# Experts in chunks of 320 rows, both layers by high and low parts and interleaved

## The edit

The rows are packed in DRAM without gaps: an expert begins at the running sum of the counts (`row`), and a chunk reads 320 rows from there. An expert with up to 320 rows is one chunk, one with up to 640 two; the chunks of an expert are counted by `passed` and `steps`, and `table` holds each chunk's first row. The rows of a chunk behind its expert's own are computed as well, and are overwritten by the next chunk's store to the same rows.

Both layers now use three products of high and low parts. For the first layer the weights are still stationary, and 320 rows move. In the second the hidden values are stationary in two blocks of 128 rows, and for the remaining 64 rows the high and the low parts lie side by side as one block of 128 columns, so that two matmuls do the work of three; the lower half of that result is added to the upper one by ScalarE and VectorE. TensorE goes through the twelve blocks of hidden units with the second layer four blocks (`LAG`) behind the first. The split of the next expert's first-layer weights is woven into the blocks 4 to 9 of each chunk (`WEAVE`), two slices of 384 elements each, the high part on ScalarE and the low part on VectorE. GpSimd now splits the second-layer weights of expert 0 too, ahead of the scatter, and SyncE loads the rows. Zeros are written to 384 or more rows behind the packed ones at the beginning of the program, instead of to all tiles during the second attention block.

```diff
-TILES = 2 * TT + NE - 1
+WIDTHS = (320,) * NE
+WIDE = max(WIDTHS)
+SUBS = 3
+EVEN = 2
+REST = WIDE - EVEN * P
+LAG = 4
+BANKS = 4
+F_RING = 3
+H_RING = 6
+WEAVE = {4: (0, 1), 5: (2, 3), 6: (4, 5), 7: (6, 7), 8: (8, 9), 9: (10, 11)}
+CHUNKS = 2 * NE
...
         def _(pe):
...
+            def turn(n):
                 pe.wait_ge(x_ld, 16 * n + 16)
+                for sub in range(SUBS):
+                    if sub > 0:
+                        pe.wait_ge(h_f_ok, (n - 1) * HC + sub + 3 * BANKS)
+                    bank = (7, 0, 1)[sub]
+                    for k in range(KT):
+                        last = pe.transpose(ps[:, bank, k * P:(k + 1) * P], xs[:, sub, k * P:(k + 1) * P], ident[:])
+                    last.then_inc(x_mm, 1)
+            def first_layer(j, b, c, width):
+                if c == 0:
+                    pe.wait_ge(x_ok, j * SUBS + SUBS)
+                    pe.wait_ge(w1_ok, j * HC + HC)
+                pe.wait_ge(h_f_ok, j * HC + c + 1)
                 for k in range(KT):
+                    for n, (w, x) in enumerate(((layer1(w1_hi, b), xT_hi), (layer1(w1_hi, b), xT_lo), (layer1(w1_lo, b), xT_hi))):
+                        last = mm(ps[:, c % BANKS, 0:width], w[:, k, c * P:(c + 1) * P], x[:, k, 0:width],
+                                  start=(k == 0 and n == 0), stop=(k == KT - 1 and n == 2))
+                last.then_inc(f_mm, 1)
+            def second_layer(j, b, c, turns, width):
+                if c == 0:
+                    pe.wait_ge(y_free, j + 1)
+                pe.wait_ge(w2_ok[b], turns * HC + c + 1)
+                pe.wait_ge(h_lo_ok, j * HC + c + 1 + F_RING)
+                for sub in range(EVEN):
+                    rows = slice(sub * P, (sub + 1) * P)
+                    for n, (part, w) in enumerate(((h_hi, w2_hi[b]), (h_hi, w2_lo[b]), (h_lo, w2_hi[b]))):
+                        last = mm(ps[:, 4 + sub, 0:C], part(c, rows), w[:, c, :],
+                                  start=(c == 0 and n == 0), stop=(c == HC - 1 and n == 2))
+                if width == WIDE:
+                    for n, w in enumerate((w2_hi[b], w2_lo[b])):
+                        last = mm(ps[:, 4 + EVEN, 0:C], h[:, c % H_RING, EVEN * P:EVEN * P + 2 * REST], w[:, c, :],
+                                  start=(c == 0 and n == 0), stop=(c == HC - 1 and n == 1))
+                last.then_inc(s_mm, 1)
+            def chunk(j, b, turns, width):
+                for c in range(HC + LAG):
+                    if c < HC:
+                        first_layer(j, b, c, width)
+                    if c == HC - 1:
+                        turn(j + 1)
+                    if c >= LAG:
+                        second_layer(j, b, c - LAG, turns, width)
...
-                        for g in range(HGS):
-                            pe.wait_ge(ld_1[b][g * WQ // HGS], pair * 16 + 16)
-                            pe.wait_ge(h_f_ok, j * HGS + g + 1)
-                            for c in range(g * HG, (g + 1) * HG):
-                                for k in range(KT):
-                                    last = mm(ps[:, g, c % HG * P:(c % HG + 1) * P], w1[b][:, k, c * P:(c + 1) * P],
-                                              xT[:, k, :], start=(k == 0), stop=(k == KT - 1))
-                            last.then_inc(h_mm, 1)
-                        turn(j + 1)
-                        pe.wait_ge(y_free, j + 1)
-                        for c in range(HC):
-                            if c % WC == 0:
-                                pe.wait_ge(w2_ok[b], pair * HC + c + WC)
...
         def _(v):
...
+            def low_slice(e, n, waited, again):
+                v.wait_ge(w1_hi_ok, waited)
+                at, b = slice_at(e, n, again), e % 2
+                at = at if again is None else v.snap(at)
+                v.tensor_tensor(w1_lo[b][:, bass.ds(at, SLICE)], w1_raw[b][:, bass.ds(at, SLICE)],
+                                f(w1_hi[b][:, bass.ds(at, SLICE)]), ALU.subtract).then_inc(w1_ok, 1)
...
+            def chunk(j, e, width, again):
+                b = e % 2
+                for c in range(HC):
+                    v.wait_ge(h_f_ok, j * HC + c + 1 + BANKS)
+                    v.tensor_copy(h_hi(c, slice(0, width)), h_f[:, c % F_RING, 0:width]).then_inc(h_hi_ok, 1)
+                    v.wait_ge(h_hi_ok, j * HC + c + 1)
+                    if width == WIDE:
+                        rest = slice(EVEN * P, WIDE)
+                        v.tensor_tensor(h_lo(c, rest), h_f[:, c % F_RING, rest], f(h_hi(c, rest)), ALU.subtract)
+                    even = slice(0, EVEN * P)
+                    v.tensor_tensor(h_lo(c, even), h_f[:, c % F_RING, even], f(h_hi(c, even)), ALU.subtract).then_inc(h_lo_ok, 1)
+                    if e < NE - 1:
+                        for n in WEAVE.get(c, ()):
+                            low_slice(e + 1, n, j * HC + HC + n + 1, again)
+                if e == NE - 1:
+                    v.sem_inc(w1_ok, HC)
+                low_x(j + 1)
+                v.wait_ge(s_mm, j * HC + 2 * HC)
+                v.wait_ge(ld_b[b], 32 * (e // 2 + 1))
+                v.wait_ge(y_st, j * 64 + 128)
+                for sub in range(EVEN):
+                    last = v.tensor_tensor(ysb[:, sub, :], ps[:, 4 + sub, 0:C], b2c[b][:], ALU.add)
+                if width == WIDE:
+                    own(v.tensor_tensor(ysb[0:REST, EVEN, :], ps[0:REST, 4 + EVEN, 0:C], b2c[b][0:REST, :], ALU.add))
+                    v.wait_ge(y_top, j + 1)
+                    last = v.tensor_tensor(ysb[0:REST, EVEN, :], ysb[0:REST, EVEN, :], ytop[0:REST, :], ALU.add)
+                last.then_inc(y_free, 1)
...
         def _(act):
...
+            def chunk(j, e, width, again):
...
+                for c in range(HC):
+                    act.wait_ge(f_mm, j * HC + c + 1 + HC)
+                    act.wait_ge(h_lo_ok, j * HC + c + 1)
+                    act.wait_ge(s_mm, j * HC + c + 1 + HC - H_RING)
+                    act.activation(h_f[:, c % F_RING, 0:width], ps[:, c % BANKS, 0:width], ACT.Relu,
+                                   bias=b1c[b][:, c:c + 1]).then_inc(h_f_ok, 1)
+                    if e < NE - 1:
+                        for n in WEAVE.get(c, ()):
+                            high_slice(e + 1, n, again)
...
+                high_x(j + 1)
```

More of the change, by code:

```diff
@@ L116, in placed @@
             return put, at
-        put, t_end = placed(-(-nc.sbuf_base // 32) * 32)
+        base = -(-nc.sbuf_base // 32) * 32
+        put, _ = placed(base)
+        xnT = put("xnT", [P, KT, N])
+        put, stream_end = placed(base)
+        xT_hi, xT_lo = put("xT_hi", [P, KT, WIDE], F32R), put("xT_lo", [P, KT, WIDE], F32R)
+        xs = put("xs", [P, SUBS, C])
+        put, t_end = placed(base + KT * N * 4)
         r_lo0 = nc.alloc_sbuf_tensor_at("r_lo0", [P, KT, N], F32R, offset=t_end[0])
@@ L123, in build_program @@
         put, first_end = placed(first_start)
-        w2_raw0, w1_0 = put("w2_raw0", [P, HC, C]), put("w1_0", [P, KT, HID])
+        w2_raw0, w1_raw0 = put("w2_raw0", [P, HC, C]), put("w1_raw0", [P, REACH])
         low0, _ = placed(first_start)
-        start = first_end[0]
+        start = first_end[0] - 4 * SLICE
         put, att_end = placed(start)
@@ L190, in build_program @@
         first = put("first", [P, NE, NE])
-        above = put("above", [P, NE, NE])
+        rules = put("rules", [P, sum(RULES.values())])
+        at_rule = dict(zip(RULES, np.cumsum([0, *RULES.values()]).tolist()))
+        bounds, numbers, ahead, minus = (rules[:, at_rule[n]:at_rule[n] + RULES[n]] for n in RULES)
+        passed = put("passed", [P, NE, STEPS])
+        begun = put("begun", [P, CHUNKS + 1, NE + 1])
+        within = put("within", [P, CHUNKS + 1, NE])
+        spot = put("spot", [P, CHUNKS + 1, NE])
         m8 = put("m8", [P, TT])
@@ L311, in piece1, with slice_at, layer1, h_hi @@
         def piece1(w, q):
-            return w[:, :, q * WN:(q + 1) * WN]
+            return w[:, q, :]
         def piece2(w, q):
             return w[:, q * WC:(q + 1) * WC, :]
+        def slice_at(e, n, again):
+            first = 0 if e % 2 == 0 else SLICE
+            other = KT * HID if e % 2 == 0 else 0
+            own_at = first + n * SLICE
+            return own_at if again is None else again * (other - own_at) + own_at
+        def layer1(w, b):
+            return w[b][:, b * SLICE:b * SLICE + KT * HID].rearrange("p (k n) -> p k n", k=KT)
+        def h_hi(c, rows):
+            return h[:, c % H_RING, rows]
+        def h_lo(c, rows):
+            at = 2 * WIDE - EVEN * P if rows.stop <= EVEN * P else WIDE - EVEN * P
+            return h[:, c % H_RING, at + rows.start:at + rows.stop]
         def store_quarter(eng, L, b, g, tile, r):
@@ L321, in store_quarter, with load_first, load_second @@
                           osb[b][r * HD:(r + 1) * HD, :]).then_inc(st_o[L][b], 16)
[L323 to L334, removed]
+        def load_first(eng, e, b, q):
```

(204 more changed lines are left out.)

140 lines of the change are left out of this document (59 added, 81 removed).

## What the kernel has to compute

```python
logits = xr @ gate_w.T + gate_b                 # xr: 1024 x 384, after a layer norm
probs = softmax(logits); topv, topi = top_k(probs, 2); topv = topv / sum(topv)
for e in range(8):
    h = relu(xr @ w1[e].T + b1[e])              # 384 -> 1536
    y = h @ w2[e].T + b2[e]                     # 1536 -> 384
    out = out + tok_w[:, e:e + 1] * y           # zero weight unless e is one of the two
```

## The kernel as it stood

| what | us |
|---|---|
| median of 3 runs | 958.7 (956.77 to 960.28) |
| span of the profiled execution | 956.6 |
| TensorE busy in the span | 894.7 (94%) |
| VectorE, ScalarE, GpSimd busy | 494.0, 326.5, 459.7 |
| the scatter of the rows, first start to last end | 610.97 to 633.40 |
| first first-layer matmul of the experts | starts at 639.89 |
| last result of the experts read from PSUM (L1088) | starts at 936.39 |
| last add of a gathered tile | starts at 953.69 |

### Profiler output for the unedited kernel

The page is one execution under the profiler, slowest core; times in us unless marked ns, Lnnn a source line. Parts: engine busy times, 40 slices in busy tenths (PEclk is TensorE's granted clock), DMA queues, the critical chain, the costliest instruction groups (busy, mean ns, idle before and its releaser), DMA issues. The chain is left out here.

```text
span 956.6 us, 18024 instructions
## 1 busy us (share of the span) xinstructions
PE 894.7 (94%) x6139; PEld 687.4 (72%) x6140; DVE 494.0 (52%) x858; ACT 326.5 (34%) x561; POOL 459.7 (48%) x359
## 2 busy tenths in 40 slices
PE   4998999999999899999999998979999999999991
PEld 3565677777765445666666556659999999999991
DVE  5336767767761636787878625604333233243234
ACT  0221345454455222465554642102223222222230
POOL 0000467867778210476767740381564565565303
PEclk9999999999999999999999998989999999999996
DMA  6148455444441030346576326521762652743314
GB/s 220 23 160 280 132 140 138 108 102 124 105 100 35 6 88 1 81 126 195 154 213 204 77 73 213 197 99 33 248 216 70 250 194 86 255 172 108 100 32 140
DMA packets 74528, 126.66 MB, mean 132 GB/s; under 512 B 14424, under 2 KB 52312, under 8 KB 74480
## 3 DMA queue, kind: packets, MB, share of 16 engines
q1 hardware_dynamic: 63312, 108.04, 37.5%
q10 hardware_dynamic: 9120, 11.74, 3.7%
q0 software_dynamic: 2048, 6.29, 2.1%
HBM read 65.70 MB, written 30.97 MB: 101 GB/s over the span
## 5 line engine op out<-in xcount | busy, mean ns | idle before, releaser
L953 DVE TENSOR_REDUCE mhalf<-ps 128x1 f32<-128x512 f32 x384 | 243.7, 681 | 96.7 <-PE ps L657 92.7
L1142 ACT ACTIVATE prob<-ps 128x1024 f32<-128x1024 f32 x192 | 190.4, 1026 | 201.4 <-PE ps L678 97.9
L537 POOL TENSOR_TENSOR qf<-qf,prob 128x1024 f32<-128x1024 f32 x79 | 188.4, 2385 | 16.2 <-POOL qf L537 8.0
L857 PE MATMUL ps<-xT,w 128*128 128x128 f32 x1440 | 165.9, 277 | 1.4 <-ACT xT L1200 1.4
L857 PEld LDWEIGHTS ps<-xT,w 128*128 128x128 f32 x1440 | 165.1, 194 | 2.1 <-issue 2.1
L657 PE MATMUL ps<-km,qm 96*128 96x512 f32 x384 | 143.9, 452 | 7.2 <-DVE mhalf L953 6.0
L668 PE MATMUL ps<-qa,ka 97*128 97x512 f32 x384 | 145.8, 423 | 2.4 <-issue 1.8
L1220 ACT ACTIVATE h_f<-ps,b1c 128x128 f32<-128x128 f32 x240 | 68.6, 369 | 215.9 <-PE ps L857 161.3
L657 PEld LDWEIGHTS ps<-km,qm 96*128 96x128 f32 x384 | 112.8, 320 | 30.3 <-DVE mhalf L953 12.9
L1082 DVE CAST h_hi<-h_f 128x512 fp32r<-128x512 f32 x60 | 37.1, 618 | 137.6 <-ACT h_f L1220 137.3
L678 PE MATMUL ps<-prob,va 128*32 128x256 f32 x1536 | 107.5, 385 | 0.0
(11 more groups left out here) (132 smaller groups left out, 924.1 us busy)
## 6 DMA issues: line engine op xcount, KB each, us to landing
w<-in_w SPq DMA_DIRECT2D x24, 768.0 KB, 11.8
w_raw<-in_w SPq DMA_DIRECT2D x24, 768.0 KB, 7.6
qa<-parts SPq DMA_DIRECT2D x72, 128.0 KB, 2.4
ka<-parts SPq DMA_DIRECT2D x72, 128.0 KB, 2.4
qb<-heads SPq DMA_DIRECT2D x12, 512.0 KB, 3.5
xs<-zero SPq DMA_DIRECT2D x8, 768.0 KB, 3.7
xs<-xs ACTq DMA_DIRECT2D x22, 192.0 KB, 2.4
ys<-ysb ACTq DMA_DIRECT2D x17, 192.0 KB, 2.7
```

The source lines that it names most:

```text
L537: pool.tensor_tensor(acc[b], acc[b], prob[:, n % NP, :], ALU.add).then_inc(a_ok[L], 1)
L857: last = mm(ps[:, g, c % HG * P:(c % HG + 1) * P], w1[b][:, k, c * P:(c + 1) * P], xT[:, k, :], start=(k == 0), stop=(k == KT - 1))
L953: v.tensor_reduce(mhalf[:, b, qt, half:half + 1], ps[:, MAX_BANK[i], :], AX.X, ALU.max).then_inc(mx_ok[L], 1)
L1142: act.activation(prob[:, s % NP, :], ps[:, 3 + 2 * (s % 2):5 + 2 * (s % 2), :].rearrange("p a b -> p (a b)"), ACT.Exp).then_inc(p_ok[L], 1)
```

## Measured

Run time went down by 0.75%.

The changed kernel takes 949.12 us (median of 10 runs, 947.44 to 955.86), the kernel before 957.65 us (10 runs); the ratio is 0.9925 with a 95% interval of 0.9903 to 0.9947. It is faster, by 8.5 us where 15.7 were forecast.

What follows compares the result with a forecast made beforehand. TensorE, never without work where the change acts, was taken as the bound: 958.7 us, less 21 us for eight chunks instead of twenty tiles, plus 5.5 us for stall, first input and last output, is 943 us; range 932 to 960 us.

Steps and rivals of the forecast that it cites:

- The number of chunks: Expert loop: eight chunks of 320 rows replace twenty tiles if no expert holds more than 320 rows; 21 us less.
- The ninth chunk: Expert loop: if one expert holds over 320 rows, another 34 us, 977 us in all; slower was given 0.15.
- The price of a chunk: TensorE per chunk: first layer 15.9 us, second 16.9, transposes 0.75, joints of the interleaving perhaps 0.5; 34 us.
- VectorE's load: VectorE per chunk: hidden values about 13 us, first-layer weights 8, input and output some 4; 25 of 34 us.
- a stall of 2 us: Blocks carrying two weight slices: VectorE needs 2.5 of 2.8 us, so a small stall is likely; 2 us on the whole.
- the splitting of hidden values: VectorE per chunk: splitting twelve blocks, at 0.62 and 0.92 us for 512 elements, takes about 13 us.
- The first input needs ... 2 us more: Before TensorE starts on the experts: three tiles must be fetched, turned and split in two; 2 us more.
- The last output ... 1.5 us more: End of the kernel: the last output is added and stored in more pieces; 1.5 us more.
- The scatter and the attention stay: Parts outside the expert chunks: the scatter and the attention were forecast to stay, with no term in the sum.
- The forecast of 272 us for eight chunks: Expert loop: eight chunks at 34 us each take 272 us, 21 us less than twenty tiles at 293 us.

## Afterwards

### Why the prediction was right in its direction and too large in its size

The kernel is faster because the eight chunks cost less TensorE time than the twenty tiles did, and it is faster by 8.5 us instead of the 15.7 us that were forecast (943 against 958.7 us) because TensorE stands still for 9.1 us in the last chunk and then runs at half clock for some 5 us. The gap comes from a wait in SyncE's program, for a stored output, ahead of its last load of rows: with that wait moved behind the load the kernel took 938.35 us, and with the awaited stores issued earlier 938.02 us, beside 948.8 us for the change as it is.

- **The number of chunks: right.** Eight chunks ran; no expert held more than 320 rows, which the trace before could not tell (it shows two or three tiles for each of the first six experts). The ninth chunk that would have made it slower did not come.
- **The price of a chunk: right.** The forecast was 34 us, from the pace of the old second layer scaled to 320 columns (0.147 us) and taken as it is for 384 (0.176 us). Measured were 33.60 us, with first-layer matmuls 0.146 us apart (45 in 6.59 us) and second-layer ones 0.173 to 0.178 us. Eight chunks at that price are 269 us, against 293 us for twenty tiles at 14.63 us.
- **VectorE's load: its size too low, its effect too high.** Forecast were 25 us of 34 and a stall of 2 us on the whole. In a steady chunk it was busy 28.8 of 33.6 us (682.8 to 716.4 us), and TensorE 33.60 us in the same stretch: there was no stall. The term that was too small is the splitting of hidden values, for which the forecast put 13 us (the 0.62 and 0.92 us per 512 elements that it names give 11.6); added up by instruction it was 19.1 us a chunk in the five chunks up to 851 us, the weights 8.9 us and input and output 3.6 us, where 8 and 4 were put without a row. It is longer where GpSimd works beside it: in those five chunks GpSimd was busy 18.9 to 21.1 us and VectorE 28.2 to 29.7, and in the next one, with the same 55 instructions of VectorE, 12.3 and 24.8 us. The first layer runs four blocks ahead of the second, which leaves room for VectorE's bursts; that this room is the reason was not tried by itself.
- **"The first input needs ... 2 us more": right.** From the issue of the first load of rows to the first first-layer matmul it is 7.0 us (639.42 to 646.44 us in the profiled execution of 953.5 us), before 4.9 us (635.03 to 639.89 us).
- **"The last output ... 1.5 us more": a little low.** From the first read of the last result to the end of the span it is 22.7 us in that execution (930.84 to 953.5 us), before 20.2 us: 2.5 us.
- **"The scatter and the attention stay": right, as far as the traces can tell.** The experts started at 637.4, 639.9, 641.6 and 646.4 us in four traces with the same code up to there, and at 639.9 us in the one trace of the kernel before. No cost of GpSimd's new work shows in this: with that work moved behind the scatter, the stage ahead of the gate took 32.6 to 35.8 us in three traces, against 31.3 to 36.8 us without the move.
- **The step that failed: the end of the expert loop, for which the sum had no term.** The forecast of 272 us for eight chunks takes the last chunk to be like the others; it took 45.3 us, 11.7 us more, and 43.9 us in a second trace. The changed code had all that was needed: each chunk turns the rows of the next one, the last chunk included; SyncE now loads the rows, where ScalarE did; and in SyncE's program the wait for expert 6's output stands ahead of the last load, while ScalarE stores that output only at blocks 8 to 11 of the last chunk (`STORE_AT`). The load was issued at 915.47 us, and TensorE had wanted the rows at 910.7 us.

The sum with measured terms: 957.65 us, less 24.2 us for the chunks (293 - 268.8), plus 11.7 us for the last chunk (45.3 - 33.6), 2.1 us for the first input and 2.5 us for the last output, is 949.8 us; 949.12 us were measured. That it comes so close is partly luck, as the start of the experts moved by 9 us and the loss of the last chunk by 1.4 us between two traces of the same code. It was luck, too, that the forecast missed by no more: chunks 3.2 us cheaper in all than put and a stall of 2 us that did not come hid part of the 11.7 us. (The slower start of the experts is left out of the sum, since it costs about as much on both sides: 2.9 us in the first chunk, with a granted clock of 0.93, and 3.9 us over the twenty tiles before.)

### What to carry to other kernels

When a loop works ahead for its next round, follow the last round by itself: its work ahead is useless but is still waited for. When loads move to another queue, read every wait in that queue's program order: a wait placed there for the tail of the kernel held up a load for which the loop waited, and it cost 10.5 us of the 21.8 us by which the kernel is faster without it (938.35 against 960.12 us on one chip). In counting an engine's time, leave a term for the first and the last round beside the steady ones.

### What the runs showed of the hardware

- **A stream of GpSimd can hold one VectorE instruction until the stream ends.** A rounding copy of 128x320 values on VectorE, 0.32 us when undisturbed, took 5.01 us in the changed kernel and 21.78 us with the weights of two experts split behind each other on GpSimd (21.70 us in a second kernel with that order); each time it ended about 0.2 us after GpSimd's last operation, and with a pause put into the stream it ended 0.2 us after the pause began. In the kernel before the first 128x512 rounding lasted 4.89 us at the same place. The Trainium skill, "SBUF — State Buffer", section "Who interferes with whom", says that VectorE's copies and casts in a two-port mode share a pair of ports with GpSimd, and that whichever comes second is blocked for the whole instruction of the other. The trace fits a block rather than a slowing, though no run shows the mode of this copy. Here the measurement goes further: the hold of 21.78 us lasted over some 30 instructions of GpSimd, each of about 0.5 to 1.0 us, and not over one.
- **The hold is not a fixed price, and what decides on it stays open.** In steady chunks, where GpSimd's work came in pieces of about 6 us with breaks between them, the same copy took 0.55 us on the mean. One that began inside such a piece, at 854.68 us, took 1.19 us, and GpSimd's piece went on for 0.9 us behind it. VectorE's normalising instructions, beside an unbroken stream of GpSimd from 577.0 to 594.5 us, took up to 1.14 us instead of 0.48 us and were not held to its end either. No run shows why the first copy was held and these were not.
- **Executions of one program differ by several microseconds, and in their granted clock.** Two of the changed kernel, 943.0 and 953.5 us long, differ by 9.1 us already at the first matmul of the experts (637.38 and 646.44 us), with mean granted clocks of 0.977 and 0.965 over the whole span.
